# Causal mask of the own diagonal block: a bf16 matmul into the scores on TensorE in place of a select on GpSimd

## What was changed

The `cut` step of GpSimd is gone, and readers of a tile wait for its exponentials only. In its place each of the four score matmuls of an own tile is followed by a second matmul into the same bank, which adds a [128, 128] bf16 mask (0, or -3.0e38 above the diagonal) to the first 128 columns: weights `masks_bf[:, 1, 0:P]`, moving operand a bf16 identity, which ScalarE now copies once beside the mask. The scheduler's model loses the cut and counts 0.08 for the added matmul, so the order of steps is drawn anew.

```diff
--- before.py
+++ after.py
...
@@ -482,6 +483,7 @@
 
             def masks():
                 act.wait_ge(masks_in, 16)
+                act.copy(ident_bf[:, :], ident[:, :]).then_inc(masks_set, 1)
                 act.copy(masks_bf[:, :, :], masks32[:, :, :]).then_inc(masks_set, 1)
 
             def norm(g, n):
@@ -687,7 +689,7 @@
             eng.wait_ge(r_free, R_BANKS + KG * HALVES)
 
         def masks_ready(eng):
-            eng.wait_ge(masks_set, 1)
+            eng.wait_ge(masks_set, 2)
 
         def stored(eng, groups=KG):
 
@@ -807,7 +809,6 @@
             hg, g, first = pairs[n]
             for t in range(first, first + PAIR):
                 out += [("st", hg, g, t, h) for h in range(HG)]
-                out += [("cut", hg, g, t)] if triangular(g, t) else []
                 out += [("add", hg, g, t) for some in sum_groups(g) if t in some[1:]]
         if n > 0:
             hg, g, first = pairs[n - 1]
...
@@ -887,17 +888,7 @@
 
     def wait_probs(eng, hg, g, t):
 
-        if triangular(g, t):
-            eng.wait_ge(cut_done, nth["cut", hg, g, t])
-        else:
-            eng.wait_ge(exp_done, nth["st", hg, g, t, HG - 1])
-
-    def cut(pool, zero, hg, g, t):
-        c0 = first_query(g, t)
-        pool.wait_ge(exp_done, nth["st", hg, g, t, HG - 1])
-        block = probs[:, tile_at[hg, g, t] % PROB_SLOTS, :, c0:c0 + P]
-        pool.affine_select(block, block, [[0, HG], [1, P]], ALU.is_ge, zero, base=0, channel_multiplier=-1)\
-            .then_inc(cut_done, 1)
+        eng.wait_ge(exp_done, nth["st", hg, g, t, HG - 1])
 
     def wait_adds(eng, hg, g, t):
 
@@ -1070,6 +1061,7 @@
         n, a = nth["st", hg, g, t, h] - 1, hg % 2
         if n == 0:
             before["banks_free"](pe)
+            before["masks_ready"](pe)
         if t == 0 and h == 0 and (hg, g) in ROWS_SET:
 
             pe.wait_ge(ones_set, ROWS_SET[hg, g])
@@ -1082,7 +1074,9 @@
         c0 = first_query(g, t)
         out = ps[:, ST_BANKS[n % len(ST_BANKS)], :]
         mm = pe.matmul(out[:, c0:GTOK], k_sb[a][:, h, P * t:P * t + P], q_sb[a][:, h, GTOK * g + c0:GTOK * g + GTOK],
-                       start=True, stop=True)
+                       start=True, stop=not triangular(g, t))
+        if triangular(g, t):
+            mm = pe.matmul(out[:, c0:c0 + P], masks_bf[:, 1, 0:P], ident_bf[:, :], start=False, stop=True)
         mm.then_inc(st_done, 1)
 
     def products(pe, hg, g, t):
...
@@ -1336,7 +1330,7 @@
             return max(ready, self.done.get(("rows", hg, g, h), 1e9), self.FREED) if t == 0 else ready
         if kind == "pv":
             hg, g, t = x[1:]
-            ready = max(self.at("st", hg, g, t, HG - 1), self.at("cut", hg, g, t))
+            ready = self.at("st", hg, g, t, HG - 1)
             if t == 0:
                 ready = max(ready, self.now["act"] if UNITS.index((hg, g)) else 0.0)
             return ready
...
@@ -1395,16 +1389,11 @@
             n = self.sts % len(ST_BANKS)
             ready = self.ready(x)
             self.sts += 1
-            pe = self.matmul(kind, ready, 0.015 + width / 2370.0)
+            pe = self.matmul(kind, ready, 0.015 + width / 2370.0 + (0.08 if triangular(g, t) else 0.0))
             if h == 0:
                 self.slot_of[x[1:4]] = self.tiles % PROB_SLOTS
                 self.tiles += 1
             done = self.st_banks[n] = self.hold("act", max(pe, self.slots[self.slot_of[x[1:4]]]), 0.05 + width / 1200.0)
-        elif kind == "cut":
-            hg, g, t = x[1:]
-            done = self.hold("pool", self.at("st", hg, g, t, HG - 1), 0.65)
-            slot = self.slot_of[hg, g, t]
-            self.slots[slot] = max(self.slots[slot], done)
         elif kind == "add":
             hg, g, t = x[1:]
             some = next(s for s in sum_groups(g) if t in s)
@@ -1412,7 +1401,7 @@
                 self.group_slot = self.groups % SUM_SLOTS
                 self.groups += 1
                 self.done["slot", hg, g, some[0]] = self.group_slot
-            ready = max(self.at("st", hg, g, t, HG - 1), self.at("cut", hg, g, t), self.sum_slots[self.done["slot", hg, g, some[0]]])
+            ready = max(self.at("st", hg, g, t, HG - 1), self.sum_slots[self.done["slot", hg, g, some[0]]])
             columns = HG * (GTOK - first_query(g, t))
             if adder(hg, g) == "vector":
                 done = self.hold("dve", ready, 0.1 + columns / 960.0)
...
@@ -1913,11 +1902,8 @@
             def _(pool):
                 first["gpsimd"](pool)
                 att["gpsimd_start"](pool)
-                zero = pool.to_reg(0.0)
                 for kind, *x in steps:
-                    if kind == "cut":
-                        att["cut"](pool, zero, *x)
-                    elif kind == "add" and adder(*x[:2]) == "gpsimd":
+                    if kind == "add" and adder(*x[:2]) == "gpsimd":
                         att["add"](pool, *x)
                     elif kind == "divide" and x[0] < NHG - 1:
                         att["divide"](pool, *x)

```

More of the change, by code:

```diff
@@ L177, in norms_and_projections @@
         "ident", "sel", "win", "b_in", "w1", "b1", "w2", "b2", "w_out", "masks_bf"))
+    ident_bf = small["ident_bf"]
     stats, mean_var, var_eps, std, rstd = (small[n] for n in ("stats", "mean_var", "var_eps", "std", "rstd"))
@@ L864, in attention @@
     q_sb, k_sb, v_sb, probs, sums, y_den = (memory[n] for n in ("q_sb", "k_sb", "v_sb", "probs", "sums", "y_den"))
-    ident, masks_bf, ones = (consts[n] for n in ("ident", "masks_bf", "ones"))
+    ident, ident_bf, masks_bf, ones = (consts[n] for n in ("ident", "ident_bf", "masks_bf", "ones"))
     chunk_max, halves, neg_parts = (consts[n] for n in ("chunk_max", "halves", "neg_parts"))
@@ L875, in attention @@
     adds_done = {engine: sem("adds_done_" + engine) for engine in ("gpsimd", "vector")}
-    tile_used, cut_done = sem("tile_used"), sem("cut_done")
+    tile_used = sem("tile_used")
     y_taken, inverted = sem("y_taken"), sem("inverted")
@@ L1222, in attention @@
             "load_early_operands": load_early_operands, "gpsimd_start": gpsimd_start,
-            "add": add, "cut": cut, "divide": divide, "tensor_step": tensor_step,
+            "add": add, "divide": divide, "tensor_step": tensor_step,
             "scalar_step": scalar_step,
@@ L1346, in ready @@
         if kind == "den":
-            return self.at("cut", *x[1:])
+            return self.at("st", *x[1:], HG - 1)
         if kind in FINAL_TENSOR_TIME:
@@ L1862, in macaron_block @@
             stats=([P, 2, GT, 6], F32), mean_var=([P, 2, GT, 2], F32), var_eps=([P, 2, GT], F32), std=([P, 2, GT], F32),
-            rstd=([P, 2, 4, GT], F32), masks_bf=([P, 2, PARTNERS * P], BF16),
+            rstd=([P, 2, 4, GT], F32), ident_bf=([P, P], BF16), masks_bf=([P, 2, PARTNERS * P], BF16),
             ones=([P, DH], F32), chunk_max=([P, ROW_SLOTS, GT, KG], F32),
```

## The program it belongs to

```python
x = x + 0.5 * ffn(layernorm(x))
q, k, v = heads(layernorm(x) @ Wqkv.T + bqkv)          # q and k are then rotated by rope
att = einsum('bhtd,bhsd->bhts', q, k) * (1.0 / sqrt(DH))
att = jnp.where(causal, att, -jnp.inf)                  # causal = tril(ones)
att = softmax(att, axis=-1)
x = x + einsum('bhts,bhsd->bhtd', att, v) @ Wproj.T + bproj
x = x + 0.5 * ffn(layernorm(x))
```

## Where the time went without the edit

| | |
|---|---|
| time, median of 3 | 663.83 us (662.79 to 678.97) |
| the profiled execution: time / span | 666.92 us / 665.1 us |
| cores' spans | 649.5 to 665.1 us |
| busy, slowest core: PE / DVE / ACT / POOL | 574.9 / 423.0 / 280.9 / 256.3 us |
| the chain that ended last | PE 60%, DMA 13%, DVE 9%, ACT 7% |
| attention stage | from about 240 to 615 us |

### Profiler output for the unedited kernel

The page is one execution under the profiler, slowest core; times in us unless marked ns, Lnnn a source line. Parts: engine busy times, 40 slices in busy tenths (PEclk is TensorE's granted clock), DMA queues, the critical chain, the costliest instruction groups (busy, mean ns, idle before and its releaser), DMA issues.

```text
span 665.1 us, 9025 instructions; the slowest of 8 cores (649.5 to 665.1 us)
## 1 busy us (share of the span) xinstructions
PE 574.9 (86%) x3280; PEld 357.7 (54%) x3280; DVE 423.0 (64%) x1022; ACT 280.9 (42%) x610; POOL 256.3 (39%) x143
## 2 busy tenths in 40 slices
PE   0688988898897478999899999999999996998685
PEld 0434765666775365645355554464555544664553
DVE  4866788566443258878565885577756756444772
ACT  2515133412010013523664656554565654445554
POOL 0170440151443454500874626635367377201000
PEclk9967999999999878786899998999799995999779
DMA  8902064246049927899100593009900070000002
GB/s 210 282 32 64 33 169 118 77 126 176 19 140 190 175 77 186 182 164 175 41 0 2 116 194 71 1 1 164 199 19 1 2 220 18 1 0 1 2 36 91
DMA packets 56860, 62.75 MB, mean 94 GB/s; under 512 B 4304, under 2 KB 40144, under 8 KB 56752
## 3 DMA queue, kind: packets, MB, share of 16 engines
q1 hardware_dynamic: 56816, 62.18, 40.1%
HBM read 39.63 MB, written 22.64 MB: 94 GB/s over the span
## 4 chain that ended last, share of the span: by engine, by line
PE 60%; DMA 13%; DVE 9%; ACT 7%; SPq 6%; issue 2%; POOL 2%; ACTq 0%; POOLq 0%; DVEq 0%
PE ps L446 12%; PE ps L1084 10%; PE ps L1101 9%; PE ps L1056 8%; DMA s_q<-q_t 6%; PE ps L1121 4%; SPq L936 4%; PE ps L1681 3%; DMA q_t<-f_qk_parts 3%; PE ps L434 2%; DMA f_x_sb<-in_x 2%; PE ps L1065 2%; ACT f_hid L513 2%; PE ps L394 2%; DVE s_y_den L1219 1%
## 5 line engine op out<-in xcount | busy, mean ns | idle before, releaser
L1159 ACT ACTIVATE s_probs<-ps 128x512 f32<-128x512 f32 (+3 forms) x384 | 159.6, 504 | 87.7 <-PE ps L1084 85.7
L1186 DVE TENSOR_REDUCE s_chunk_max<-ps 128x1 f32<-128x512 f32 x192 | 126.9, 683 | 54.4 <-PE ps L1056 54.4
L1024 POOL TENSOR_TENSOR s_sums<-s_probs 128x2048 f32<-128x2048 f32 (+1 forms) x26 | 111.3, 4280 | 91.3 <-ACT s_probs L1159 61.4
L1056 PE MATMUL ps<-s_k,s_q 96*128 96x512 f32 (+1 forms) x320 | 125.6, 450 | 20.2 <-DVE s_chunk_max L1183 14.2
L1084 PE MATMUL ps<-s_q,s_k 106*128 106x512 f32 (+3 forms) x384 | 124.9, 394 | 7.5 <-ACT s_probs L1159 7.2
L446 PE MATMUL ps<-f_w_mm,f_xt 128*128 128x512 f32 x480 | 120.5, 406 | 3.5 <-DVE f_xt L592 3.5
L361 POOL TENSOR_TENSOR f_products<-f_qkv,f_rope 128x512 f32<-128x512 f32 x48 | 60.5, 1289 | 134.3 <-DVE f_qkv L622 120.4
L446 PEld LDWEIGHTS ps<-f_w_mm,f_xt 128*128 128x128 f32 x480 | 91.4, 194 | 25.3 <-DVE f_xt L592 5.1
L1084 PEld LDWEIGHTS ps<-s_q,s_k 106*128 106x128 f32 x384 | 72.4, 198 | 49.1 <-ACT s_probs L1159 29.1
L1056 PEld LDWEIGHTS ps<-s_k,s_q 96*128 96x128 f32 x320 | 63.9, 209 | 56.7 <-DVE s_chunk_max L1183 21.6
L1183 DVE CUSTOM_DVE_ANT_0 ps<-ps,s_masks_bf 128x256 f32<-128x256 f32 (+1 forms) x128 | 70.9, 562 | 25.2 <-PE ps L1056 25.0
(11 more groups left out here) (98 smaller groups left out, 648.6 us busy)
## 6 DMA issues: line engine op xcount, KB each, us to landing
s_k<-k_t SPq DMA_DIRECT2D x21, 512.0 KB, 14.1
k_t<-f_qk_parts SPq DMA_DIRECT2D x32, 256.0 KB, 4.2
s_q<-q_t SPq DMA_DIRECT2D x21, 256.0 KB, 16.0
q_t<-f_qk_parts SPq DMA_DIRECT2D x16, 256.0 KB, 3.6
v_all<-f_qkv SPq DMA_DIRECT2D x4, 1024.0 KB, 6.6
s_v<-v_all SPq DMA_DIRECT2D x8, 512.0 KB, 17.5
f_x_sb<-in_x SPq DMA_DIRECT2D x3, 1024.0 KB, 6.8
f_qkv<-in_w_qkv SPq DMA_DIRECT2D x4, 768.0 KB, 14.5
```

The lines of the kernel that those rows point to most:

```text
L1024: eng.tensor_tensor(out, source, probs[:, tile_at[x] % PROB_SLOTS, :, c0:], ALU.add)\
L1056: mm = pe.matmul(bank[:, 0:width], q_sb[a][0:3 * DH, h, row:row + P], k_sb[a][0:3 * DH, h, GTOK * c:GTOK * c + width], start=True, stop=True)
L1159: act.activation(probs[:, tile % PROB_SLOTS, h, c0:GTOK], ps[:, ST_BANKS[n % len(ST_BANKS)], c0:GTOK], ACT.Exp)\
L1186: dve.tensor_reduce(largest, scores, AX_X, ALU.max).then_inc(max_free, 1)
```

## Measured

The edit cost 1.9% of the run time.

| | before | after |
|---|---|---|
| time, median | 663.31 us (660.68 to 678.97) | 677.01 us (672.99 to 694.41) |
| ratio | | 1.0192, 95% interval 1.0143 to 1.024 |
| profiled execution, slowest core's span | 665.1 us | 670.9 us |
| busy PE / DVE / ACT / POOL | 574.9 / 423.0 / 280.9 / 256.3 us | 590.4 / 425.6 / 283.4 / 234.7 us |

The change made the kernel 1.9% slower. GpSimd lost 21.6 us of work and TensorE gained 15.5 us of busy time.

A forecast was written before the change was run, and what follows sets the result against it. The prediction took TensorE to bound the kernel where the change acts: about 11 us of the added matmuls' 14 us would land, less 5 us for the removed wait, plus 6 us, giving 669.5 us, likely 659 to 680.

The forecast's parts named there:

- The new order moves this by a few us either way: Whole kernel: the order of steps, redrawn from changed tile readiness, shifts the forecast by a few us in either direction.
- A mask matmul costs 0.11 us of TensorE: Attention's own tiles: each of 128 added mask matmuls takes 0.08 to 0.14 us, at 0.11 us 14 us in all.
- About four fifths of that lands, 11 us: Attention: a fifth of the matmuls' 14 us falls where TensorE has room, as in the last unit, leaving about 11 us.
- Removing the select wins the one wait of 5 us and not the 22 us of select time: Attention: TensorE hardly waited for GpSimd's 32 selects, so dropping them gains about 5 us on the path, not 22 us.
- The rival forecast, 660 us by a tighter order: Attention: bf16 matmuls at half price (about 6 us), 5 us wait gone, order a few us tighter; no separate chance given.

## Looking back

### Why the time came inside the range, by luck and another way than was forecast

The forecast was 669.5 us in a range of 659 to 680, as a sum of plus 11 us for the added matmuls, minus 5 us for the removed wait, and a few us either way for the redrawn order. The kernel took 677.01 us against 663.31 us, a ratio of 1.0192. That the range held it is luck: the term put at a few us either way turned out the largest, and the others came out smaller than forecast.

**The main cause is the redrawn order of the last stage.** The order of the steps on every engine comes from a list scheduler that walks a model of the engines. Taking the select out of the model and counting 0.08 us for each added matmul moved steps far behind the place of the change: 486 of TensorE's 972 steps of attention and the last stage stand at another place. Attention goes through eight units, and the last stage, projection and second half block, begins beside the last of them. The second projection of the second block of 256 tokens, which had run inside that unit, moved behind it, and the hidden steps of the last block, which had been interleaved with the block ahead, come alone at the end. From the end of attention to the end of the kernel, 48.9 us became 63.6 us (medians of 8 cores). With the whole change kept and only the steps from the last unit on put back in the order of the kernel before, the kernel took 664.3 us, 1.0001 of before, and that stretch 47.9 us. With the select kept, no matmul added and only the order new, it took 672.59 us, 1.0119 of before.

**"The new order moves this by a few us either way": the step that failed.** Alone the new order costs 1.2% with the selects (7.9 us), 1.4% with no mask at all (1.0092 / 0.995, 9.5 us) and 1.7% with the matmuls (1.0192 / 1.002, 11.4 us). The forecast had looked at attention, where the changed steps are; there the new order is if anything faster, 290.6 us against 294.6 us with no mask in either, though some 2.6 us of such a gain is only work of the last stage that no longer runs beside the last unit.

**"A mask matmul costs 0.11 us of TensorE": right beside the widest scores, high beside the narrowest.** The spacing of score matmuls of 512 columns with and without a mask gives 0.36 - 0.235 = 0.12 us, 15.4 us for 128. For scores of 128 columns a score and its mask take 0.19 us against 0.16 us for a score alone (medians), and by such medians over all widths the 128 cost about 9 us.

**"About four fifths of that lands, 11 us": mis-sized.** Against the same order with no mask at all, the matmuls cost 0.7% (4.7 us) in the order of the kernel before and 1.0% (6.6 us) in the new one. The step behind this was that TensorE, busy 49.73 of 50 us, is full. It isn't: matmul records overlap and reach over short stalls. The weight loads show these; over five units of one core, those of the score and chunk matmuls waited 30.1 us for ScalarE and VectorE without the mask matmuls and 23.8 us with them, so 6.3 us of at most 9.6 us of new work took the place of waiting. The Trainium skill, page "Perfetto Trace Analysis", section "Identifying the Most-Contended Engine", warns that matmul busy time tells little about how full TensorE is, and points to the busy share of weight loads; in the trace of the kernel before that was 26.31 of 50 us where the matmuls showed 49.73.

**"Removing the select wins the one wait of 5 us and not the 22 us of select time": right in kind, a little high.** With select and mask both out, in the order of the kernel before, the kernel took 661.0 us, 0.995 of before, about 3 us. In the new order the select is worth 1.0119 / 1.0092, 1.8 us.

**The rival forecast, 660 us by a tighter order:** the new order gained little in attention, 1.4 us with the matmul mask when the last stage keeps its old order (295.2 against 296.6 us), and lost 15 us behind it.

What stays open is which of the moved steps of the last stage costs most. With the second block's projection, statistics and normalisation alone moved back, the last stage fell from 63.6 to 58.6 us and the kernel to 673.39 us (1.0148 of before, interval 1.009 to 1.0205). The remaining 10 us lie in the order of the steps behind. The traces show two things in them, which no run took apart. The eight hidden steps of the last block come after all other work. And the granted clock over the last stage is 0.80 in every kernel with the new order there and 0.92 to 0.95 with the old one; TensorE's matmuls are busy at the lower level for 19.9 us in place of 6.6 us, and half of the added 13.3 us, 6.7 us, is an upper estimate of what the clock costs.

### To carry to other kernels

Where a list scheduler orders the work from a model, a local change is two changes: the edit and a new order everywhere. Hold the order fixed to price the edit, compare the traces stage by stage, and look at the stages behind the change first; here the edit was worth 0.2% and the order 1.7%. And read an engine's slack from the waits of its loads, not from the busy share of pipelined matmuls.

### What the runs showed of the hardware

A matmul of 128 bf16 columns between fp32r matmuls of 512 columns costs 0.12 us of TensorE's time. The next matmul starts 0.04 us after it, and the start after that comes 0.32 us later in place of 0.235 us. That the next weights (0.20 us to load) no longer hide behind it is the likely reason, which no run varied.

The order of the steps moves the granted clock too. At the end of the kernel after, TensorE waits 0.2 to 0.75 us again and again for ScalarE's activations between short matmuls; the clock falls to 0.50 between 660 and 661 us, so that sixteen short matmuls take 1.97 us in place of 1.10 us, and the last four output matmuls run at 0.54 of the full clock. Before, they ran at 1.00. The windows view of just these matmuls, after and then before (the clock is the third number from the end):

```profile
663.90:667.80 3.90, 3.71 (x4) 1.17 (x4) 0.76 (x2) 0.00 (x0) 0.00 (x0) 0.54 0.04 17
```

```profile
659.90:661.90 2.00, 1.96 (x4) 0.67 (x4) 0.69 (x1) 0.00 (x0) 0.00 (x0) 1.00 0.00 0
```

These four matmuls alone are 1.75 us of the difference. The granted clock is near the lower of its two levels, 1.2 GHz, in the first row, and at the upper, 2.4 GHz, in the second. The Trainium skill, page "TensorE: Matmul & The Clock Gate", section "What's actually happening", describes a gate that goes by how busy TensorE has been of late. The trace agrees only in part: TensorE ran 28 matmuls in the 8.9 us ahead of the last four in the kernel after and 45 before, yet its busy time there was nearly the same, 5.81 and 5.90 us, and the kernel before also waited 0.5 to 0.8 us several times and stayed at 1.00.
